# Layer 1's attention with the local units one batch step later

### What is the reference?

```python
def _L1_attn_ref(x, pos_emb, global_memory, conv_w, conv_b, gate_w, gate_b, out_w, out_b):
    x = x + pos_emb[:S][None]
    w = xp.reshape(B, nW, WIN, H, hd)
    attn = jnp.einsum('bnqhd,bnkhd->bnhqk', w, w) * scale
    attn = jax.nn.softmax(attn, axis=-1)
    local = jnp.einsum('bnhqk,bnkhd->bnqhd', attn, w)
    comp = jax.lax.conv_general_dilated(x.transpose(0, 2, 1), conv_w, window_strides=(4,), ...) + conv_b[None, :, None]
    gt = jnp.concatenate([comp, jnp.broadcast_to(global_memory, (B, G, D))], axis=1)
    ga = jax.nn.softmax(jnp.einsum('bshd,bghd->bhsg', xm, gt) * scale, axis=-1)
    glob = jnp.einsum('bhsg,bghd->bshd', ga, gt).reshape(B, S, D)
    mix = jax.nn.sigmoid(jnp.concatenate([local, glob], axis=-1) @ gate_w + gate_b)
    out = mix * local + (1.0 - mix) * glob
    return out @ out_w + out_b
```

### What does the change do?

The three local units that stood at the end of the step of batch i stand in the next step, all four now between the first products of the following batch. The global sums, the turns, the gate and the transposes of the maxima are placed anew around them. The local exponentials get a home of their own, the tile `b12` (a bias of layer 1's experts, which is therefore loaded in the tail, after the last local unit). All local units use banks 6 and 7 in turn. VectorE's and ScalarE's orders follow. At the very end of the kernel each batch's rows are waited for on a semaphore of their own, not in pairs.

```diff
-        expT_l = [e... for e in expT]
+        expT_l = [e... for e in (b12[:, 0:4, :], b12[:, 4:8, :])]
-        UNIT_BANK = ((6, 7), (4, 6))
+        UNIT_BANK = (6, 7)
...
 # SyncE
-            blocks(0, "load_b", [(wgl[:, :, :, :], io["wgl"]), (b12[:, :, :], io["b12"].partition_broadcast(P))])
+            blocks(0, "load_b", [(wgl[:, :, :, :], io["wgl"])])
...
+                sp.wait_ge(S["c_al"], NB * 4)
+                settled(sp)
+                sp.dma_start(b12[:, :, :], io["b12"].partition_broadcast(P)).then_inc(S["load_b"], 16)
...
-                sp.dma_start(yall[:, b, :, :, :], yres[b]).then_inc(S[f"load_y{b // 2}"], 16)
+                sp.dma_start(yall[:, b, :, :, :], yres[b]).then_inc(S[y_loaded(b)[0]], 16)
...
 # VectorE
             def step(i):
                 a, b, c, d, f = i + 1, i - 1, i - 2, i - 3, i + 2
+                if ok(b):
+                    norm_local(b, 0, 0)
                 if ok(i):
                     max_local(i, 0)
                 if ok(b):
+                    norm_local(b, 0, 1)
+                if ok(a):
+                    global_keys(a, a % 2)
+                if ok(b):
+                    norm_local(b, 1, 0)
+                if ok(i):
+                    max_local(i, 1)
+                if ok(b):
                     norm_local(b, 1, 1)
-                if ok(a):
-                    global_keys(a, a % 2)
                 if ok(d):
                     router(1, d, 0.0, 0)
-                if ok(i):
-                    max_local(i, 1)
+                if ok(a):
+                    max_global(a, 0)
                 if ok(d):
                     router(1, d, 0.0, 1)
                     place(1, d)
-                if ok(a):
-                    max_global(a, 0)
...
-                if ok(i):
-                    norm_local(i, 0, 0)
                 if ok(a):
                     max_global(a, 3)
-                if ok(i):
-                    norm_local(i, 0, 1)
-                    norm_local(i, 1, 0)
...
 # ScalarE
-                if k >= 2:
+                if k in (2, 3):
                     a.wait_ge(S[f"c_pv{k % 2}"], pv_count(b, k - 2))
+                elif k < 2 and b:
+                    a.wait_ge(S[f"c_pv{k % 2}"], pv_count(b - 1, k + 2))
                 elif b:
-                    a.wait_ge(S["c_al"], (b - 1) * 4 + 2 * k + 2)
+                    a.wait_ge(S["c_al"], (b - 1) * 4 + 2 * (k - HG) + 2)
...
-                if ok(b):
-                    mixed_T(b, b % 2, 0)
-                if ok(i):
                     exps(i, 0)
...
                 if ok(b):
+                    mixed_T(b, b % 2, 0)
+                if ok(i):
+                    exps(i, 2)
+                if ok(b):
                     mixed_T(b, b % 2, 1)
                 if ok(i):
-                    exps(i, 2)
                     less_max_local(i)
+                    exps(i, 3)
                     local_values(i)
-                    exps(i, 3)
...
 # TensorE
             def max_T_global(b):
                 if b:
-                    t_.wait_ge(S["c_nl"], normed(b - 1, 0, 1))
+                    t_.wait_ge(S["c_ng"], b)
...
             def step(i):
                 if ok(i):
                     again_global(i, p, 0)
                     max_T_global(i)
                 if ok(b):
-                    turn_out(b, 0)
+                    attend_local(b, 0, 0)
                 if ok(i):
                     less_global(i, 0)
                 if ok(a):
                     compress(a, a % 2)
                 if ok(i):
                     score_local(i, p, 0)
                 if ok(b):
-                    attend_local(b, 1, 1)
+                    attend_local(b, 0, 1)
                 if ok(d):
                     route(d)
                 if ok(i):
                     again_global(i, p, 1)
                     less_global(i, 1)
-                    attend_global(i, 0)
+                if ok(b):
+                    attend_local(b, 1, 0)
+                if ok(i):
                     score_local(i, p, 1)
                 if ok(b):
-                    turn_out(b, 1)
+                    attend_local(b, 1, 1)
+                if ok(i):
+                    again_global(i, p, 2)
+                    less_global(i, 2)
+                if ok(b):
+                    turn_out(b, 0)
                 if ok(d):
                     rank(1, d)
                 if ok(i):
-                    again_global(i, p, 2)
-                    less_global(i, 2)
+                    attend_global(i, 0)
+                if ok(b):
+                    turn_out(b, 1)
+                if ok(a):
+                    score_global(a, a % 2, 0)
+                if ok(i):
                     attend_global(i, 1)
                     max_T_local(i)
-                if ok(a):
-                    score_global(a, a % 2, 0)
-                if ok(i):
-                    attend_global(i, 2)
-                    local_values(i, p)
                     again_global(i, p, 3)
                     less_global(i, 3)
+                    local_values(i, p)
+                if ok(a):
+                    score_global(a, a % 2, 1)
+                if ok(i):
+                    attend_global(i, 2)
                 if ok(b):
                     gate(b, b % 2)
-                if ok(a):
-                    score_global(a, a % 2, 1)
                 if ok(i):
                     attend_global(i, 3)
                     again_local(i, p, 0)
                 if ok(b):
                     out(b)
                 if ok(a):
                     global_values(a)
                     score_global(a, a % 2, 2)
                 if ok(i):
-                    attend_local(i, 0, 0)
                     again_local(i, p, 1)
-                    attend_local(i, 0, 1)
                 if ok(a):
                     score_global(a, a % 2, 3)
                 if ok(c):
                     h2_T(c)
-                if ok(i):
-                    attend_local(i, 1, 0)
...
             def tail(t):
+                attend_local(t, 0, 0)
+                attend_local(t, 0, 1)
+                attend_local(t, 1, 0)
                 attend_local(t, 1, 1)
```

More of the change, by code:

```diff
@@ L122, in build @@
         expT = [w0uv[:, 4 * i:4 * i + 4, :] for i in range(2)]
-        expT_l = [e.rearrange("p g n -> p (g n)").rearrange("p (t h k q) -> p t h k q", t=2, k=2, q=WIN) for e in expT]
+        expT_l = [e.rearrange("p g n -> p (g n)").rearrange("p (t h k q) -> p t h k q", t=2, k=2, q=WIN)
+                  for e in (b12[:, 0:4, :], b12[:, 4:8, :])]
         w0d_rows = w0d[:, :, :, :].rearrange("p a c n -> p (a c n)").rearrange("p (a n) -> p a n", n=T)
@@ L354, in recurrent_rows, with y_loaded @@
                 step(i)
+        def y_loaded(b):
+            if b < NB // 2:
+                return f"load_y{b}", 16
+            name, earlier = (("load_a", 16 * NB), ("load_d", 16 * NB), ("load_s", 16 * NB), ("load_b0", 32 * NB))[b - NB // 2]
+            return name, earlier + 16
         def settled(eng):
@@ L990, in norm_local @@
                 v.wait_ge(S["c_al"], b * 4 + 2 * l + t + 1)
-                pv = bank[UNIT_BANK[l][t]][:, 0:H * (2 * DH + 1)].rearrange("p (h w c) -> p w h c", w=2, c=2 * DH + 1)
+                pv = bank[UNIT_BANK[t]][:, 0:H * (2 * DH + 1)].rearrange("p (h w c) -> p w h c", w=2, c=2 * DH + 1)
                 if b:
@@ L1032, in step @@
                 if ok(b):
-                    norm_local(b, 1, 1)
+                    norm_local(b, 0, 1)
                 if ok(a):
                     global_keys(a, a % 2)
+                if ok(b):
[3 more added lines that the diff above has]
+                if ok(b):
+                    norm_local(b, 1, 1)
                 if ok(d):
                     router(1, d, 0.0, 0)
-                if ok(i):
-                    max_local(i, 1)
+                if ok(a):
+                    max_global(a, 0)
                 if ok(d):
@@ L1070, in tail @@
             def tail(t):
+                norm_local(t, 0, 0)
+                norm_local(t, 0, 1)
+                norm_local(t, 1, 0)
                 norm_local(t, 1, 1)
@@ L1107, in _ @@
             for b in range(NB):
-                v.wait_ge(S[f"load_y{b // 2}"], 32)
+                v.wait_ge(S[y_loaded(b)[0]], y_loaded(b)[1])
                 add_experts(b, "f_x", xall[:, b, :, :], gball[:, b, :], yall[:, b, :, :, :])
@@ L2058, in compress @@
                 t_.wait_ge(S["c_xT"], b + 1)
-                if b >= 2:
-                    t_.wait_ge(S["c_nl"], normed(b - 2, 1, 0))
+                if b >= 3:
+                    t_.wait_ge(S["c_x"], b - 2)
+                elif b == 2:
+                    t_.wait_ge(S["c_va"], VA_STEPS)
                 for k in range(4):
@@ L2184, in attend_local @@
                 t_.wait_ge(S["c_exp"], b * UNITS + (HG + l) * NHG + NHG)
-                if l == 0:
+                if l:
+                    t_.wait_ge(S["c_nl"], normed(b, 0, t))
+                elif t:
```

(22 more changed lines are left out.)

### Where does the old version spend its time?

The page is one execution under the profiler, slowest core; times in us unless marked ns, Lnnn a source line. Parts: engine busy times, 40 slices in busy tenths (PEclk is TensorE's granted clock), DMA queues, the critical chain, the costliest instruction groups (busy, mean ns, idle before and its releaser), DMA issues.

```text
span 1408.1 us, 20877 instructions
## 1 busy us (share of the span) xinstructions
PE 1131.9 (80%) x6836; PEld 685.1 (49%) x6836; DVE 832.1 (59%) x2040; ACT 499.2 (35%) x1129; POOL 637.8 (45%) x708
## 2 busy tenths in 40 slices
PE   2777766876756999289999999999951899999990
PEld 1345554554534566144565565465441455555550
DVE  2488898888651222245466678666563465566554
ACT  1323333333233566123433434433410334444440
POOL 0278888888851455521242445543355122322221
PEclk8889989887777999658999999999975999999995
DMA  7666546467116322211011111100012511111105
GB/s 291 164 154 144 138 120 151 122 159 159 36 45 217 93 78 69 71 32 42 9 46 37 36 50 52 41 22 28 26 41 67 173 38 31 37 33 39 35 19 187
DMA packets 96047, 117.28 MB, mean 83 GB/s; under 512 B 11176, under 2 KB 81320, under 8 KB 92984
## 3 DMA queue, kind: packets, MB, share of 16 engines
q1 hardware_dynamic: 86984, 97.46, 26.1%
q0 software_dynamic: 8704, 17.97, 3.9%
q10 hardware_dynamic: 256, 0.53, 0.2%
HBM read 85.35 MB, written 32.17 MB: 83 GB/s over the span
## 4 chain that ended last, share of the span: by engine, by line
PE 46%; DVE 5%; issue 3%; DMA 1%; POOL 1%; SPq 1%; ACT 1%; POOLq 0%; DVEq 0%; ACTq 0%
PE bank L1955 9%; PE bank L2197 4%; PE bank L1941 4%; PE bank L2140 4%; PE bank L2094 3%; PE bank L1965 3%; PE bank L2147 3%; PE bank L2106 2%; PE bank L2177 2%; PE bank L1949 2%; PE bank L2179 2%; PE bank L2166 2%; PE bank L2211 1%; PE bank L2162 1%; DVE hh L984 1%
## 5 line engine op out<-in xcount | busy, mean ns | idle before, releaser
L1154 POOL DMA_INDIRECT slots<-pay,slot x128 | 133.5, 1043 | 76.3 <-issue 66.3
L1169 POOL DMA_INDIRECT y<-region,xin x80 | 77.0, 963 | 191.7 <-ACT region L1525 171.4
L1955 PE MATMUL bank<-wgl,rows 128*128 x288 | 138.4, 603 | 5.8 <-ACT rows L1508 5.8
L970 DVE TENSOR_REDUCE rows<-bank 128x4 f32<-128x512 f32 x128 | 79.5, 683 | 74.0 <-PE bank L2094 73.7
L1508 ACT ACTIVATE rows<-bank 128x256 f32<-128x256 f32 x216 | 80.9, 383 | 100.7 <-PE bank L1949 99.7
L1169 POOL DMA_INDIRECT y<-hh,region x64 | 61.4, 960 | 119.6 <-ACT hh L1525 105.0
L727 DVE TENSOR_TENSOR rows<-bank,w0uv 128x512 f32<-128x512 f32 x72 | 49.7, 691 | 95.5 <-PE bank L1955 86.5
L1192 POOL TENSOR_TENSOR region<-region 128x512 f32<-128x512 f32 x64 | 93.2, 1469 | 15.0 <-DVE region L857 13.9
L719 DVE TENSOR_TENSOR rows<-region,bank 128x256 f32<-128x256 f32 x72 | 30.3, 421 | 114.2 <-ACT region L1513 114.2
L1644 ACT ACTIVATE w0uv<-bank 128x512 f32<-128x512 f32 x128 | 66.1, 602 | 87.2 <-PE bank L2147 87.2
L1949 PEld LDWEIGHTS bank<-consts,rows 128*128 128x128 f32 x432 | 57.8, 142 | 73.9 <-issue 50.2
(11 more groups left out here) (319 smaller groups left out, 2490.8 us busy)
## 6 DMA issues: line engine op xcount, KB each, us to landing
region<-vrdram SPq DMA_DIRECT2D x16, 1024.0 KB, 9.6
region<-vrdram SPq DMA_DIRECT2D x32, 512.0 KB, 8.8
xin<-slots SPq DMA_DIRECT2D x80, 65.0 KB
region<-slots SPq DMA_DIRECT2D x64, 65.0 KB, 1.9
wgl<-in_wgl SPq DMA_DIRECT2D x1, 4096.0 KB, 12.7
rows<-y SPq DMA_DIRECT2D x8, 512.0 KB, 4.1
wgl<-y SPq DMA_DIRECT2D x8, 512.0 KB, 7.5
xres<-x SPq DMA_DIRECT2D x12, 256.0 KB, 2.3
```

The costliest lines, as they stand in the source:

```text
L970: V.tensor_reduce(maxg[:, t, g * QD:g * QD + HG], bank[g].rearrange("p (h k) -> p h k", h=HG), axis=AX, op=ALU.max).then_inc(S["c_mx"], 1)
L1154: p.indirect_dma_start(io["slots"], bass.IndirectOffsetOnAxis(ap=slot_of(l, b)[:, k, t:t + 1], axis=0), pay_of(l, b)[:, k, t, :], None).th ...
L1169: p.indirect_dma_start(io["y"], bass.IndirectOffsetOnAxis(ap=xins[par][:, h, k, P + 1:P + 2].bitcast(U32), axis=0), bYs[par][:, h, k, :], ...
L1955: ins = M(bank[k][:, :], bT[:, k, tile(c)], wgl[:, bass.ds(ex_of[h][k], 1), c, :].squeeze(1), start=c == 0, stop=c == FC - 1)
```

### How long did it take before?

| | |
|---|---|
| median of 3 runs | 1416.0 us (1414.62 to 1419.92) |
| the profiled execution | 1409.9 us, span 1408.1 us |
| TensorE matmuls busy | 1131.9 us (80%) |
| VectorE busy | 832.1 us (59%) |
| ScalarE busy | 499.2 us (35%) |
| GpSimd busy | 637.8 us (45%) |
| TensorE, 800 to 850 us of the span | 49.84 of 50 us busy, granted clock 0.97 |
| TensorE, 850 to 900 us | 49.84 of 50 us, granted clock 1.00 |
| TensorE, 900 to 950 us | 49.84 of 50 us, granted clock 0.93 |

### What did the forecast say?

It took TensorE to bound the kernel while layer 1's attention batches overlap; 1.3 + 4.5 + 2.7 - 3.5 = 5 us a step, halved to 2.5 us, gave 20 us in eight steps: 1434 us, range 1406 to 1454.

### Did it help?

Run time went up by 7.1%.

| | before | after |
|---|---|---|
| median | 1417.15 us, 10 runs (1413.76 to 1423.7) | 1519.64 us, 10 runs (1510.86 to 1526.61) |
| ratio, 95% interval | | 1.0711 (1.0682 to 1.074) |
| span of the profiled execution | 1408.1 us | 1524.4 us |
| mean granted clock over the span | 0.881 | 0.832 |

The account below looks back on a forecast made before the run.

Parts of the forecast that it names:

- The front gains 1.3 us by the work in it: Beginning of a step: gains 5.85 us of local units, gives the turns to the middle; about 1.3 us net, waits kept.
- The middle gains 4.5 us of moved work and 2.7 us of new waits: Middle of a step: first global sums, turns and rank add some 4.5 us; waits for sums and maxima copies about 2.7 us.
- The end gives back 3.5 us: End of a step: loses 5.85 us of local units, but waits for maxima and exponentials stay; only 3.5 us come back.
- TensorE's clock stays as it is: Layer 1's attention: an unstated assumption; the prediction's sum had no term for a change of TensorE's clock.
- The sum was halved, since waits might absorb part: All eight steps: the 5 us a step halved to 2.5 us, as existing waits may absorb part; 20 us in all.
- The tail grew by 8 us, not by 3: Tail after the last step: predicted to grow by about 3 us for three local units.
- The finer waits at the very end: End of the kernel: finer waits on the last loads were to give about 3 us back.
- The way the prediction named to the other side: Front: local units fill waits and free banks 6 and 7; every step loses 2 us, giving 1400 us; faster 0.24.

### Why was the prediction wrong?

The prediction said 1434 us, with 1406 to 1454 as its range, by 5 us of loss a step that were then halved (2.5 us in eight steps are 20 us, which from the median of 1416.0 us gives 1436 us). Measured were 1519.6 us, 16 us a step in the six middle steps of the eight. Its steps, one by one; the front of a step is the stretch from the first global products to the end of the third subtraction of maxima, the middle goes on to the first local products, the end to the next step's first products.

**The front gains 1.3 us by the work in it: about right.** In the one middle step in which the changed kernel's front ran at full clock, it took 21.4 us; before it was 20.5 us on average, so 0.9 us.

**The middle gains 4.5 us of moved work and 2.7 us of new waits: right.** It grew from 13.3 to 21.3 us; with wide products added at the end of the step, which kept the clock up on the whole, it was 20.6 us, which is a gain of 7.3 us against 7.2. With these products and an order of the middle close to the old one it was 2.5 us shorter still, which are the waits, and 4.8 us longer than before, which is the moved work. Of these waits 1.0 us came back in the end of the step, and the whole kernel was only 7.6 us faster for the old order.

**The end gives back 3.5 us: wrong.** It gave back 0.5 us (17.8 to 17.3 us), though 5.85 us of local units had left it. From the third scores' maxima to the next step's first products one step took 10.61 us with three units in between and full clock throughout, and 11.07 us without units and with over 3 us of half clock. The prediction named the waits that stay, for VectorE's maxima and ScalarE's exponentials, and then still put down 3.5 us; it should have added up that way without the units. Another run bears it out: with three of the four units a third as long, in the kernel before, the end was 1.3 us shorter and the next front 1.0 us longer, and the whole kernel only 9 us faster, though nearly 4 us of TensorE's work had gone from each step. A part of what did not come back seems to be the clock's: of the changed kernel's ends one with a clock of 0.90 took 16.62 us, and the next, with 0.66, took 18.93 us:

```profile
929.77:948.70 18.93, 16.63 (x166) 10.50 (x162) 12.46 (x22) 4.90 (x10) 11.02 (x14) 0.66 0.26 77
```

**TensorE's clock stays as it is: wrong, and the largest miss.** The sum had no term for it. Time at half clock (1.2 instead of 2.4 GHz) grew from 4.0 to 29.0 us a step. Most of it begins in the end of the step, where nothing fills the waits any more, and lasts through the front. Windows of the changed kernel:

```profile
803.00:809.00 6.00, 5.21 (x36) 2.55 (x42) 4.80 (x7) 2.11 (x5) 0.00 (x0) 1.00 0.00 0
809.00:810.00 1.00, 1.00 (x40) 0.85 (x32) 0.97 (x3) 0.00 (x0) 0.00 (x0) 0.78 0.00 0
810.00:811.00 1.00, 1.00 (x26) 0.57 (x10) 0.97 (x4) 0.00 (x0) 0.00 (x0) 0.50 0.06 16
...
815.00:821.00 6.00, 5.31 (x20) 2.22 (x18) 3.18 (x5) 1.38 (x2) 2.48 (x4) 0.50 0.29 84
821.00:835.00 14.00, 14.00 (x86) 11.09 (x85) 3.34 (x8) 3.38 (x7) 7.20 (x7) 0.50 0.06 18
835.00:841.00 6.00, 6.00 (x31) 3.47 (x31) 1.51 (x4) 0.53 (x2) 0.00 (x0) 0.56 0.00 0
841.00:847.00 6.00, 6.00 (x73) 4.85 (x74) 3.90 (x10) 1.54 (x4) 0.00 (x0) 1.00 0.00 0
```

And its timeline, in this step and in the next:

```profile
806.90 2.68 PE L2185 MATMUL bank<-region,hT 32*64 32x256 f32 x27 [0.79 <-DVE rows L981]
...
812.40 3.54 PE L2113 MATMUL bank<-rows,wsh 32*128 32x512 f32 x8 [0.80 <-ACT b L1663]
...
821.64 3.47 PE L2214 MATMUL bank<-region,b 128*128 128x34 f32 x16
...
888.20 1.87 PE L2214 MATMUL bank<-region,b 128*128 128x34 f32 x16
```

TensorE waits for the maxima from 806.1 to 806.9, the clock falls to 0.50 between 809 and 810, the wait for the exponentials (to 812.4) is already at half clock, and full clock is back only between 835 and 841. The same local unit takes 3.47 us at half clock and 1.87 us at full clock. Over the step the clock costs 29.0 - 21.4 = 7.6 us in the front and, by comparison with the run with products added at the end, 0.7 us in the middle.

The Trainium skill, page "TensorE: Matmul & The Clock Gate", section "A second HAM failure mode: psum-queue depth-cycling", tells of a kernel that cycles through PSUM banks, so that TensorE idles a little between groups of matmuls and its clock swings between the two levels. The trace agrees as far as this step goes: the clock goes from 1.00 to 0.50 some 3 us behind a wait of 0.79 us for a bank.

That filling in the end of the step brings the clock back is shown. With four wide products a batch added there, on banks that nobody reads, the changed kernel took 1472.8 us instead of 1519.6 us, half clock was down to 4.0 us a step, and the front back to 21.2 us. The wait of 0.78 us for the maxima and the fall behind it were still there; only the return came within 4 us. The same four products in the middle gave 1562.1 us in one execution and no gain of clock. With three units made one wide product each the changed kernel took 1477.9 us: the clock still fell in the end, but the front left half clock sooner, so the narrow matmuls prolong it.

That the waits alone make the clock fall is not shown. The kernel before has its 4 us of half clock a step too, in three of the six steps with no wait of TensorE in sight ahead of the fall. One of them, from 837.80 to 841.30 us:

```profile
837.80:841.30 3.50, 3.50 (x20) 1.03 (x20) 3.01 (x20) 0.00 (x0) 0.14 (x1) 0.51 0.00 0
```

And the changed kernel's next end had the same two waits (0.79 and 0.80 us) and the same work, and there the clock was back after less than 4 us and the whole front ran at full clock.

**The sum was halved, since waits might absorb part: wrong.** Nothing absorbed the middle's 7.3 us. With the clock kept up the step was still 7.9 us longer than before.

**The rest.** The tail grew by 8 us, not by 3; its four local units stand in a row there and take 10.5 us at a clock of 0.67. The finer waits at the very end and all else behind the tail gave 2 us instead of 3. The way the prediction named to the other side, that units fill waits in the front and free the banks, was not seen: the front became longer in five of six middle steps by 8 us and more, and in none of them shorter than 21.4 us.

**The main cause of the measured outcome.** The change moved 5.85 us of local units out of the end of a step, where taking them out gives back only 0.5 us (the hand-overs of the banks between TensorE, VectorE and ScalarE take most of that time in any case), into the front. A global sum, the turns and the rank gave way to them and went into the middle, where TensorE is the bound; that and the new waits there cost 7.3 us a step. And time at half clock grew from 4.0 to 29.0 us a step, which cost 8.3 us, nearly all in the front. With 0.9 us more work in the front and 0.5 us less in the end these make up the 16 us a step. The clock's part is shown by the run with products added at the end (1472.8 us instead of 1519.6 us), the moved work's part by the run that kept the clock up and put the middle's order back: its middle was still 4.8 us longer than before. Moving only three units back to the end gave 1504.7 us and not the old time: the middle stayed long (22.1 us), and half clock was still 22.8 us a step, from falls in the front and in the end.

**What stays open.** What decides whether the clock comes back soon or stays down for some 30 us is not known beyond the runs above; with three units back, it stayed down for over 50 us from an end in which TensorE was busy throughout. That the front's length is set by the hand-overs, as the end's mostly is, is argued and not shown: with one unit in it instead of four it was no shorter, but at a lower clock. The new home of the local exponentials, the banks 6 and 7 for all units and the later load of the bias were not tried by themselves; with three units back and the middle kept, the kernel still has them, so that they could hold a part of its loss. The trace shows no wait of TensorE for them in the attention.

### What carries over to other kernels?

Ahead of moving work on a busy TensorE, take the work out of its old place on paper and add up the other engines' hand-overs there: if they fill the time nearly alone, the work was nearly free, and little comes back. Then ask where the displaced work lands, and put it only into stretches that the others bound. And read the granted clock stretch by stretch: filling that looks like a cost can be what brings the clock back after a fall, so a change that opens waits in one stretch can be paid for in the next one.

### What did the runs show of the hardware?

The granted clock fell from 1.00 to 0.50 some 3 us behind a single wait of 0.79 us, and with many narrow matmuls after it it stayed there for about 30 us (from between 809 and 810 to between 835 and 841 us), though the matmul rows show TensorE 14.00 of 14 us busy in the stretch 821 to 835 us. So a busy share near 100% doesn't say that the clock is high. It fell with no wait in sight too: 6.23 of 6.23 us busy at 1.00, then 16.49 of 16.49 us busy at 0.50. And the same waits with the same work were followed by 30 us of half clock in one step and by less than 4 us in the next. Thirty-two products of 128x512 made a kernel 47 us faster in one place, and in another, in a single execution, 42 us slower.
